# Summing sixteen gathered rows on VectorE: one reduction down the columns in place of four halving additions

**Profile.** How to read it: one execution, slowest core, us unless ns; L and a number is a source line. 1 busy time by engine, 2 the same in 40 slices (tenths; PEclk the granted TensorE clock), 3 DMA queues, 4 the chain that set the end, 5 groups by cost and what they waited for, 6 DMA issues and landing times.

```text
span 3194.7 us, 61961 instructions
## 1 busy us (share of the span) xinstructions
PE 2852.7 (89%) x20048; PEld 2066.6 (65%) x20304; DVE 2507.8 (78%) x9865; ACT 2230.2 (70%) x5187; POOL 2166.6 (68%) x2053
## 2 busy tenths in 40 slices
PE   5488899999988999999998889999998888999998
PEld 5356666766666666676665666666666666676666
DVE  3988888778888788888678888878777888888733
ACT  1377777777777777677677777777766776777665
POOL 0577777676667777667567777767665777776661
PEclk8699999999999899899899999989998999999898
DMA  4111111111111112111111111111111111111110
GB/s 150 42 56 57 55 47 52 51 54 51 45 48 57 53 55 57 50 44 50 44 51 54 57 55 46 52 48 56 51 39 43 56 57 53 55 48 44 41 46 15
DMA packets 80116, 166.54 MB, mean 52 GB/s; under 512 B 41713, under 2 KB 42162, under 8 KB 79282
## 3 DMA queue, kind: packets, MB, share of 16 engines
q0 software_dynamic: 65536, 134.35, 14.7%
q1 hardware_dynamic: 14258, 28.22, 2.8%
HBM read 161.38 MB, written 1.05 MB: 51 GB/s over the span
## 4 chain that ended last, share of the span: by engine, by line
PE 49%; ACT 16%; DVE 16%; POOL 9%; issue 8%; DMA 2%; SPq 0%; DVEq 0%; ACTq 0%
PE psW L410 13%; POOL G L314 9%; PE psS L329 7%; PE psM L340 6%; PE psR L351 5%; ACT G L565 5%; ACT ew L547 4%; PE psR L357 4%; DVE G L714 3%; PE psR L372 2%; DVE big L858 2%; PE psS L334 2%; DMA G<-table,idx 1%; ACT pT L640 1%; PE psM L518 1%
## 5 line engine op out<-in xcount | busy, mean ns | idle before, releaser
L314 POOL DMA_INDIRECT G<-table,idx x2048 | 2162.9, 1056 | 971.3 <-issue 627.4
L410 PE MATMUL psW<-tab,ew 128*128 128x128 f32 x8192 | 1140.1, 287 | 0.0
L410 PEld LDWEIGHTS psW<-tab,ew 128*128 128x128 f32 x8192 | 1040.3, 200 | 47.7 <-issue 47.7
L565 ACT ACTIVATE G<-G,wgt 128x128 f32<-128x128 f32 x2048 | 653.3, 397 | 74.0 <-DMA G<-table,idx 72.4
L547 ACT ACTIVATE ew<-psR 128x1024 f32<-128x1024 f32 x512 | 495.6, 1021 | 111.6 <-PE psR L358 96.6
L704 DVE SCALAR_TENSOR_TENSOR ew<-psR,ew 128x1024 f32<-128x1024 f32 x256 | 312.6, 1221 | 265.6 <-PE psR L358 156.8
L925 DVE TENSOR_REDUCE col<-psS 128x1 f32<-128x256 f32 (+7 forms) x288 | 216.8, 753 | 234.8 <-PE psS L330 232.3
L556 ACT ACTIVATE over<-psR,shift 128x1024 bf16<-128x1024 f32 x256 | 285.4, 1115 | 112.5 <-PE psR L358 96.7
L351 PE MATMUL psR<-turned,sel 64*128 64x512 bf16 x1024 | 326.9, 396 | 32.0 <-DVE ew L704 29.7
L358 PE MATMUL psR<-turned,sel 64*128 64x512 bf16 x1024 | 328.6, 402 | 0.0
L357 PE MATMUL psR<-turned,sel 64*128 64x512 bf16 x1024 | 328.4, 402 | 0.2
(11 more groups left out here) (133 smaller groups left out, 3919.8 us busy)
## 6 DMA issues: line engine op xcount, KB each, us to landing
G<-table,idx POOLq DMA_INDIRECT x2048
xin<-x SPq DMA_DIRECT2D x32, 512.0 KB
tab<-dense SPq DMA_DIRECT2D x4, 2048.0 KB, 10.5
out<-y SPq DMA_DIRECT2D x32, 32.0 KB
tab<-w_tok SPq DMA_DIRECT2D x4, 144.0 KB
iota<-iota_d SPq DMA_DIRECT2D x1, 256.0 KB
iota<-iota_d SPq DMA_DIRECT2D x1, 224.0 KB
kT<-w_pk SPq DMA_DIRECT2D x1, 128.0 KB
```

Of the source, the lines that this page charges most:

```text
L314: pool.indirect_dma_start(G[:, h % 2, k, :], None, table, bass.IndirectOffsetOnAxis(idx[:, t % 2, h, k:k + 1], 0),).then_inc(gathered[h], 16)
L410: last = pe.matmul(psW[:, 0:KV], ew[beta // 2 % EW][:, beta % 2, q * P:(q + 1) * P], tab[k][:, c, :], start=(c == 0), stop=(c == CHUNKS - 1))
L565: last = nc.scalar.mul(G[:, h % 2, k, :], G[:, h % 2, k, :], wgt[:, t % 2, h, k:k + 1])
```

**Old kernel.**

| | before |
|---|---|
| median of 3 runs | 3211.31 us (3193.41 to 3220.74) |
| profiled execution: time, span | 3196.62 us, 3194.7 us |
| TensorE matmul busy | 2852.7 us (89%) |
| VectorE busy | 2507.8 us (78%) |
| ScalarE busy | 2230.2 us (70%) |
| GpSimd busy | 2166.6 us (68%) |
| chain that ended last: TensorE, ScalarE, VectorE, GpSimd, issue | 49%, 16%, 16%, 9%, 8% |

**Computes.**

```python
kv_scores, indices = _pk(x, Wq_pk, pk_keys)              # b, n, 8 heads, 16
ind = indices + offsets[None, None, :, None]
k = jnp.einsum('bnhk,bnhkd->bnhd', kv_scores, keys_table[ind])
v = jnp.einsum('bnhk,bnhkd->bnhd', kv_scores, values_table[ind])
sim = jnp.einsum('bihd,bjhd->bhij', q, k)                # causal
out = jnp.einsum('bhij,bjhd->bhid', softmax(sim), v)
```

**Patch.** The three in-place halving additions over the rows and the last addition into `kvn[0]` are replaced by one `tensor_reduce` that takes the buffer with the row index innermost: 128 sums of 16 elements in each partition, 512 bytes apart. The waits ahead of it and the release behind it are those of before.

```diff
                 dve.wait_ge(scaled, n + 1)
                 if n:
                     dve.wait_ge(m_read, M_USE["kT", (n - 1) // GROUP, (n - 1) % GROUP] + 1)
-                rows = G[:, h % 2]
-                for half in (8, 4, 2):
-                    link(nc.vector.tensor_tensor(rows[:, 0:half], rows[:, 0:half], rows[:, half:2 * half], ALU.add))
-                nc.vector.tensor_tensor(kvn[0][:], rows[:, 0], rows[:, 1], ALU.add).then_inc(kv_summed, 1)
+                nc.vector.tensor_reduce(kvn[0][:], G[:, h % 2].rearrange("p k c -> p c k"), AX_X, ALU.add).then_inc(kv_summed, 1)
```

**Estimate beforehand.** TensorE was taken to bound the kernel, within a chain of waits through every engine that includes the sixteen-row sum. A third of 124 us, 40 us, on 3211 gave 3251 us; predicted 3250 us, range 3200 to 3315.

**Effect.** Run time went up by 1.3%.

The changed kernel takes 3237.51 us (median of 14 runs, 3220.16 to 3282.01); the kernel before, run beside it, takes 3200.16 us (14 runs, 3170.35 to 3229.84). The ratio is 1.0132, with a 95% interval of 1.0097 to 1.0167. By the ratio the change costs 0.0132 * 3200.16 = 42 us, by the medians 37.

The account below looks back on a forecast made before the run.

Parts of the forecast that it names:

- slower by over 1%: Whole kernel: the likeliest of three cases, chance 0.60, against 0.33 for within 1% and 0.07 for faster by over 1%.
- The length of the new instruction: VectorE's sixteen-row sum: one column reduction takes 3.71 us against 2.74, so 0.97 us more a head, 124 us over 128 heads.
- the strongest way to the other side: Same sum: walking columns costs f32 nothing, 2.30 us replace 2.74, time about 3193 us; no chance of its own given.
- The page on it: VectorE's column reads: crossing to a new 16-byte line pays a penalty, agreeing with 1.74 ns an element against 1.05.
- The number of instructions: VectorE's sum: four additions of 1224, 692, 425 and 296 ns, about 34 ns idle before each of the last three, go.
- What part reaches the end: Halving additions on VectorE: 96 of 300 busy us lie in the chain, so a third of 124 us, 40 us, counts.
- The late release of the gather buffer: Gather, 9% of the chain: later release may add time, but it fetches ahead into a second buffer, so nothing was added.

**Why the prediction was right.**

The prediction put the change at 3250 us, 40 us slower, and slower by over 1% as the likeliest case. Measured were 3237.51 us against 3200.16, a ratio of 1.0132 (1.0097 to 1.0167), or 42 us. Of the 12 us between 3250 and 3237.51, 11 are the starting point: the forecast began at 3211 us, the median of three runs. Main cause: the one reduction reads f32 elements that lie 512 bytes apart and so takes 3.69 us where the four additions took 2.74, 128 times, and of these 121 us of VectorE time about a third reaches the end, 42 us by the ratio.

- **The length of the new instruction.** The prediction took the price of the kernel's only other reduction down columns, 1.74 ns an element with 151 ns fixed, and got 3.71 us. It is 3685 ns, so with the same fixed part (3685 - 151) / 2048 = 1.73 ns an element. That other reduction steps 32 bytes in f16 and this one 512 bytes in f32, and the price is the same. Read side by side, the same 2048 elements took 2283 ns, 1.04 ns an element, and the kernel took 0.9942 of the time before: the order of the reads alone decides whether this change is slower or faster. That was also the strongest way to the other side that the prediction named (a reduction of 2.30 us and a time 18 us shorter); its price is right for reads that do not jump, and these jump.
- **The page on it.** The Trainium skill, "SBUF — State Buffer", in its remark on cachelines under "Door 1: The DMA port swizzle", says that accesses crossing to a new 16-byte line pay a penalty; the 1.73 ns against 1.04 ns agrees. A step of 32 bytes is already past such a line, and the step of 512 bytes measured no dearer.
- **The number of instructions.** Four became one, and the idle time between them went, about 34 ns three times. That is 0.1 us of 2.74; it was in the sum and could not carry it. The Trainium skill, "VectorE: DVE Perf Modes", section "Rules for kernel authors", advises for chained operations to keep their count low; here the lower count was the slower form, because of how the one instruction reads.
- **What part reaches the end.** The prediction took the additions' share of the chain against their busy time, 96 of 300 us, as the price of any VectorE time there: a third of 124 us. VectorE occupied 121 us more in the sums, and 42 us of that reached the end by the ratio, also a third. That only a part counts is shown: VectorE's idle time ahead of the selection of `ew` fell from 265.6 to 200.7 us. The size of the part is in some measure luck. The 96 us come from a share rounded to 3%; the same view with one decimal has 2.5%:

```profile
by line: PE psW L410 13.1%; POOL G L314 9.1%; issue 8.4%; PE psS L329 7.3%; PE psM L340 6.3%; PE psR L351 5.1%; ACT G L565 5.1%; ACT ew L547 4.3%; PE psR L357 3.8%; DVE G L714 2.5%; PE psR L372 1.9%; DVE big L858 1.9%; PE psS L334 1.7%; DMA
```

  That is 80 us of 300, and would have given 33 us. The runs at an equal granted clock of TensorE point the other way: there the change costs an estimated 53 us, 44% of 121. And the share is no constant of the line: after the change the sum holds 8.4% of the chain, 271 us of the 472 that it is busy.
- **The late release of the gather buffer.** The prediction added nothing for it. Most of the cost needs no late release: with 0.96 us of idle work put behind the release of each head, the kernel took 3235.49 us, 1.0122 of the time before (1.0074 to 1.0171). With 0.97 us put ahead of the additions, so that the release is late too, it was 1.0141 (1.009 to 1.0193), and the two can't be told apart by their ratios. At an equal clock they can: an estimated 34 us with the early release and 46 with the late one. So by this estimate about 12 us were left out. TensorE's wait for the sum agrees: 5.1 us before, 9.0 with the idle work behind the release, 47.1 after the change. What costs without a late release is what stands behind the sum in VectorE's order, such as its read of a later tile's norm input, for which TensorE waits 12.6 us before, 39.0 after, and 39.7 with the idle work behind the release. GpSimd waits longer for the freed buffer as well, 316.1 us for 252.0, although its share of the chain fell from 9% to 2%; whether any of the 12 us go through the gather, or all through the later turn of the key, is not shown.

What stays open: the part that counts is measured for about one microsecond a head at this place, and for the 0.46 us that the side-by-side read took away (18.6 us by its ratio, of 58; an estimated 25 at an equal clock, 43%). The intervals of the ratios are too wide to tell a third from two fifths, and which of the two holds at an equal clock rests on the straight line through the runs.

**What to carry to other kernels.**

Before several additions over rows are folded into one reduction down the columns, price the reduction per element from one in the same trace that also jumps: here 1.73 ns against 1.04 ns outweighed three instructions saved. For an engine that is neither idle nor the bottleneck, the share of a line's busy time that lies on the chain gave the right size for a small change to that line, but not a sharp one: 27% by the unrounded share, 35% measured by the ratio, 44% at an equal clock. Where a long instruction releases other engines, idle instructions of about the same length behind and ahead of the release tell what its own place in the engine's order costs and what the release adds. And a difference of 1% is read best between runs of the same granted clock: here 0.01 of clock went with 27 us, and the change cost 42.

**What the runs showed of the hardware.**

The price of a jump in a VectorE reduction came out the same in the two cases measured: 1.74 ns an element at 32 bytes in f16 and 1.73 ns at 512 bytes in f32, against 1.04 to 1.05 ns side by side in SBUF (f32) and PSUM (f32). All of them take the 151 ns of the PSUM reductions as the fixed part. An f16 reduction side by side had the f32 price as well: 784 elements in 961 to 967 ns, (961 - 151) / 784 = 1.03 ns each.

The time of one and the same kernel went with TensorE's mean granted clock: over 17 runs of the kernel before, from 3164.14 us at 0.954 to 3232.0 us at 0.927.
